# Two hardware loops written out as straight code, spare semaphore increments taken out, and results added straight into the output tensor

## The edit

Both loops are unrolled in Python on all engines, so that every wait compares with a constant. All increments of `tick` go. `fused` is no longer an internal tensor but the output itself: attention stores into it, the indirect adds go to it with a bound, so that rows past the last token are dropped, and the filling of the spare rows and the last copy go.

```diff
-def rsqrt_steps(nc, g, tick, rstd, mv, var_eps, half, pool, count):
-    g.sem_inc(tick, 1)
+def rsqrt_steps(nc, g, rstd, mv, var_eps, half, pool, count):
     nc.gpsimd.tensor_scalar(var_eps, mv, EPS, None, ALU.add).then_inc(pool, 1)
...
# encoder and attention, on every engine (13 turns, 5 batches):
             for R in (R_AHEAD, R_FIRST, R_SECOND):
                 steps(R, 0)
-            with pe.Fori(0, LOOPS) as it:
+            for it in range(LOOPS):
                 steps(R_LOOP, it)
...
# tick, for instance in the encoder's spill (SP) and in attention (PE):
                     for g in range(3):
-                        sp.sem_inc(tick, 1)
                         sp.wait_ge(stacked[s][g], per_turn(R, it, 192, 192))
-                sp.sem_inc(tick, 1)
                 await_step(sp, R, it, "dve", ("qk", s, 2), now)
...
-                        if i == 4:
-                            pe.sem_inc(tick, 1)
                         bank = 0 if i < 2 else 1
...
                             if p == 0:
-                                pe.sem_inc(tick, 1)
                                 await_step(pe, R, it, "dve", ("v", 4), now)
...
# end of the encoder:
-            sp.dma_start(fused[B * N:B * N + BLOCK, :].rearrange("(p i) d -> p i d", i=4), empty[:, :, 0:D]).then_inc(filled, 16)
...
# experts:
-            flat = lambda t: t.rearrange("r d -> (r d)").rearrange("(p f) -> p f", p=P)
-            sp.dma_start(flat(out_dram[0:B * N, :]), flat(fused[0:B * N, :])).then_inc(stored, 16)
-            sp.wait_ge(stored, 16)
...
                         g.indirect_dma_start(fused, bass.IndirectOffsetOnAxis(ap=ids[:, n, i:i + 1], axis=0),
-                                             y[n % 2][:, i, :], None, compute_op=ALU.add).then_inc(scattered[n % 2], 16)
+                                             y[n % 2][:, i, :], None, bounds_check=B * N - 1, oob_is_err=False,
+                                             compute_op=ALU.add).then_inc(scattered[n % 2], 16)
...
-    fused = internal("fused", [B * N + BLOCK, D])
+    fused = out.rearrange("b n d -> (b n) d")
```

More of the change, by code:

```diff
@@ L243, with encoder_phase @@
     closes = staticmethod(last_part)
-def encoder_phase(nc, dram, tokens, table, slots_in, fused):
+def encoder_phase(nc, dram, tokens, table, slots_in):
     TURNS = LAYERS * B // 2
@@ L313, in encoder_phase @@
         stacked = [[sem(f"stacked{s}_{g}") for g in range(3)] for s in range(2)]
-        ones_set, tick, made, lane_in, blank, filled = (sem(n) for n in ("ones_set", "tick", "made", "lane_in", "blank", "filled"))
+        ones_set, made, lane_in, blank, filled = (sem(n) for n in ("ones_set", "made", "lane_in", "blank", "filled"))
         h_dram = tokens[0:B * N, :].rearrange("(b n) d -> b n d", n=N)[:, IMG:N, :].rearrange(
@@ L523, in steps @@
                         sc.wait_ge(act, R.done(it, "act", step, now + 1))
-                        sc.sem_inc(tick, 1)
                         for r in range(2):
@@ L548, in _ @@
                 steps(R, 0)
-            with sc.Fori(0, LOOPS) as it:
+            for it in range(LOOPS):
                 steps(R_LOOP, it)
@@ L575, in moments @@
                     link(last)
-                    v.sem_inc(tick, 1)
                     for i in range(4):
@@ L691, in _ @@
                 steps(R, 0)
-            with v.Fori(0, LOOPS) as it:
+            for it in range(LOOPS):
                 steps(R_LOOP, it)
@@ L726, in steps @@
                         g.wait_ge(tok_dve, 4 + 3 * IT)
-                        rsqrt_steps(nc, g, tick, rstd[0:IR, :], mv[0:IR, :, 1], var_eps[0:IR, :], half[0:IR, :], tok_pool, 1)
+                        rsqrt_steps(nc, g, rstd[0:IR, :], mv[0:IR, :, 1], var_eps[0:IR, :], half[0:IR, :], tok_pool, 1)
                     elif kind == "words":
@@ L753, in steps @@
                         g.wait_ge(ln, R.done(it, "ln", step, now + 1))
-                        rsqrt_steps(nc, g, tick, rstd[:, :], mv[:, :, 1], var_eps[:, :], half[:, :], pool,
+                        rsqrt_steps(nc, g, rstd[:, :], mv[:, :, 1], var_eps[:, :], half[:, :], pool,
                                     R.done(it, "pool", step, now + 1) - 1)
@@ L784, in _ @@
                 steps(R, 0)
-            with g.Fori(0, LOOPS) as it:
+            for it in range(LOOPS):
                 steps(R_LOOP, it)
@@ L960, in _ @@
                 steps(R, 0)
-            with sp.Fori(0, LOOPS) as it:
+            for it in range(LOOPS):
                 steps(R_LOOP, it)
@@ L972, in _ @@
             sp.wait_ge(made, 16 * 7)
-            sp.wait_ge(filled, 16 * (NBLOCKS + 1))
+            sp.wait_ge(filled, 16 * NBLOCKS)
             for s in range(2):
@@ L1175, in attention_phase @@
         max_in = [sem(f"max_in{g}") for g in range(GROUPS)]
-        rst, pool_res, tick = sem("rst"), sem("pool_res"), sem("tick")
+        rst, pool_res = sem("rst"), sem("pool_res")
         route, rst2, route_in, route_set, scattered = (sem(n) for n in ("route", "rst2", "route_in", "route_set", "scattered"))
@@ L1283, in steps @@
                         g.wait_ge(ln, per_batch(R, it, 15, BASE + 15 + 10))
-                        rsqrt_steps(nc, g, tick, rstd[:, :], mv[:, :, 1], var_eps[:, :], half[:, :], rst,
+                        rsqrt_steps(nc, g, rstd[:, :], mv[:, :, 1], var_eps[:, :], half[:, :], rst,
                                     per_batch(R, it, 2, BASE + 2 + 1))
@@ L1295, in steps @@
                         await_step(g, R, it, "route", ("r", "stats"), now)
-                        rsqrt_steps(nc, g, tick, rstd2[:, :], mv2[:, :, 1], var_eps2[:, :], half[:, :], rst2,
+                        rsqrt_steps(nc, g, rstd2[:, :], mv2[:, :, 1], var_eps2[:, :], half[:, :], rst2,
                                     per_batch(R, it, 2, 1 - 2))
@@ L1810, in added, with blocks_phase @@
         return {"mm": {"t": 1, "up": 1, "down": 1}, "act": {"up": 1, "hi": 1}, "dve": {"t": 2, "down": 2, "lo": 1}}[name].get(step[0], 0)
-def blocks_phase(nc, dram, table_dram, slots_in, fused, which, mine, out_dram):
+def blocks_phase(nc, dram, table_dram, slots_in, fused, which, mine):
     R = Region(Blocks, [], blocks_steps(), {n: 0 for n in Blocks.names}, 0, range(BUFFERS))
@@ L1835, in blocks_phase @@
         ring = [ctx.enter_context(nc.psum_tensor(f"m_ring{i}", [P, 512], F32)) for i in range(BUFFERS)]
-        fixed_in, mm, act, dve, shared, stored = (sem(n) for n in ("fixed_in", "mm", "act", "dve", "shared", "stored"))
+        fixed_in, mm, act, dve, shared = (sem(n) for n in ("fixed_in", "mm", "act", "dve", "shared"))
         scattered = [sem(f"scattered{k}") for k in range(2)]
@@ L1962, in build @@
     tokens = internal("tokens", [(B + 1) * N, D])
-    fused = internal("fused", [B * N + BLOCK, D])
+    fused = out.rearrange("b n d -> (b n) d")
     table = internal("expert_table", [EXPERTS * P, ROW])
     slots_in = internal("slots_in", [NBLOCKS * BLOCK, XW])
-    encoder_phase(nc, dram, tokens, table, slots_in, fused)
+    encoder_phase(nc, dram, tokens, table, slots_in)
     with ExitStack() as ctx:
@@ L1970, in build @@
         attention_phase(nc, dram, tokens, fused, slots_in, which, mine)
-        blocks_phase(nc, dram, table, slots_in, fused, which, mine, out.rearrange("b n d -> (b n) d"))
+        blocks_phase(nc, dram, table, slots_in, fused, which, mine)
 def kernel(**inputs):
```

## The program it belongs to

```python
h = tok(x)                                    # 8 x 49 patches: projection, layernorm
h = concat([h, txt(x_txt)], axis=1)           # 8 x 512 words: 4 encoder layers, 12 heads of 16, FF 768
h = h + attn(layernorm(h))                    # 12 heads of 64, 561 x 561, the diagonal masked
h = h + ffn(layernorm(h))                     # top 2 of 8 experts per token, 192 -> 768 -> 192, gelu

# attn: softmax(q k^T * scale, diagonal at -987654321) v, then W_out
# ffn:  out[t] = sum over the token's two experts of share * (gelu(x w_up + b_up) w_down + b_down)
```

## The kernel as it stood

| what | value |
|---|---|
| median of 3 runs | 4164.06 us (4157.66 to 4174.01) |
| profiled execution, time | 4161.31 us |
| profiled execution, span | 4159.6 us |
| PE busy | 3763.3 us, 90% of the span, 21662 instructions |
| DVE busy | 2357.1 us, 57% |
| ACT busy | 2112.2 us, 51% |
| POOL busy | 1132.8 us, 27% |
| mean granted TensorE clock | 0.95 of full |
| instruction queues (q8, q14) | 1.93 MB and 0.70 MB |

### Profiler output for the unedited kernel

One profiled execution on the slowest core, in us unless ns is written; L12 is line 12 of the kernel. 1 busy time (PEld: TensorE's weight loads), 2 busy tenths in 40 slices (PEclk: granted clock), 3 DMA queues, 4 the chain that ended last, 5 costly groups with the idle time before them and its releaser, 6 DMA issues. The chain is left out here.

```text
span 4159.6 us, 65381 instructions
## 1 busy us (share of the span) xinstructions
PE 3763.3 (90%) x21662; PEld 2485.8 (60%) x21662; DVE 2357.1 (57%) x4409; ACT 2112.2 (51%) x3234; POOL 1132.8 (27%) x1036
## 2 busy tenths in 40 slices
PE   4899999999999999999985899999999999939998
PEld 3355555555555555555543667666666666628887
DVE  6566666666666666666652546465564655634443
ACT  0555545455554545455541575675665756613332
POOL 5133323233332323323232010102111021034444
PEclk7899999999999999999987899999999999979999
DMA  7342333424333333423326111111111111115664
GB/s 172 96 119 85 102 106 89 117 75 119 92 105 90 96 111 84 126 75 111 96 79 212 42 28 34 37 32 39 35 32 36 32 39 34 26 74 140 149 141 108
DMA packets 237691, 355.05 MB, mean 85 GB/s; under 512 B 40208, under 2 KB 138528, under 8 KB 234000
## 3 DMA queue, kind: packets, MB, share of 16 engines
q1 hardware_dynamic: 213344, 294.23, 24.9%
q0 software_dynamic: 23376, 57.40, 6.2%
q10 hardware_dynamic: 768, 0.79, 0.1%
HBM read 225.70 MB, written 112.63 MB: 81 GB/s over the span
## 5 line engine op out<-in xcount | busy, mean ns | idle before, releaser
L643 DVE TENSOR_REDUCE mx<-ring 128x2 f32<-128x1024 f32 x768 | 919.6, 1222 | 502.1 <-PE ring L406 498.2
L535 ACT ACTIVATE probs<-ring 128x1024 f32<-128x1024 f32 x768 | 767.7, 1025 | 413.9 <-PE ring L419 412.8
L1734 DVE TENSOR_REDUCE a_nmx<-a_ring 128x1 f32<-128x561 f32 (+1 forms) x480 | 344.3, 736 | 198.1 <-PE a_ring L1392 102.1
L1453 ACT ACTIVATE a_ring<-a_ring,a_nmx 128x561 f32<-128x561 f32 (+1 forms) x480 | 334.0, 696 | 216.9 <-DVE a_nmx L1734 215.6
L406 PE MATMUL ring<-k_stack,q_stack 48*128 48x512 f32 x1536 | 359.9, 481 | 63.4 <-ACT probs L535 22.9
L419 PE MATMUL ring<-q_stack,k_stack 64*128 64x512 f32 x1536 | 362.7, 489 | 53.3 <-DVE mx L643 39.7
L1292 POOL TENSOR_SCALAR_AFFINE_SELECT a_probs<-a_probs 128x256 f32<-128x256 f32 (+1 forms) x240 | 95.4, 397 | 1131.2 <-ACT a_probs L1489 1085.3
L433 PE MATMUL acc<-probs,vals 128*32 128x512 f32 x3072 | 396.6, 637 | 1.3 <-ACT probs L535 1.3
L1489 ACT ACTIVATE a_probs<-a_ring 128x561 f32<-128x561 f32 (+1 forms) x480 | 287.5, 637 | 175.1 <-PE a_ring L1392 172.2
L1392 PE MATMUL a_ring<-a_k_hh,a_q_hl 128*128 128x256 f32 (+1 forms) x960 | 312.3, 340 | 23.6 <-DVE a_q_hl L1714 11.4
L419 PEld LDWEIGHTS ring<-q_stack,k_stack 64*128 64x128 f32 x1536 | 142.6, 189 | 287.6 <-DVE mx L643 101.4
(11 more groups left out here) (231 smaller groups left out, 6916.7 us busy)
## 6 DMA issues: line engine op xcount, KB each, us to landing
q_stack<-qk_scratch SPq DMA_DIRECT2D x576, 64.0 KB, 2.3
k_stack<-qk_scratch SPq DMA_DIRECT2D x576, 64.0 KB, 2.4
qk_scratch<-qk_hi SPq DMA_DIRECT2D x32, 768.0 KB, 3.6
qk_scratch<-qk_lo SPq DMA_DIRECT2D x32, 768.0 KB, 5.1
a_q_hm<-a_q_hl SPq DMA_DIRECT2D x48, 280.5 KB
a_k_hh<-a_k_hh SPq DMA_DIRECT2D x48, 280.5 KB
tokens<-h_out SPq DMA_DIRECT2D x33, 384.0 KB, 2.7
h_in<-tokens SPq DMA_DIRECT2D x32, 384.0 KB, 4.0
```

Of the source, the lines that this page charges most:

```text
L535: nc.scalar.activation(probs[n % 2][:, pair:pair + 2, x // 2, :], buf[:, :, :], ACT.Exp, scale=DK ** -0.5).then_inc(act, 1)
L643: nc.vector.tensor_reduce(mx[s][:, i, :].rearrange("p (r t) -> p r t", r=2)[:, :, t], buf[:, :, :], AX, ALU.max).then_inc(dve, 1)
L1453: nc.scalar.activation(buf, buf, ACT.Exp, bias=nmx[0:r, i, h:h + 1], accum_out=sums[0:r, i, h:h + 1]).then_inc(act, 1)
L1734: nc.vector.tensor_reduce(nmx[0:r, i, h:h + 1], flat(buf)[0:r, 0:N], AX, ALU.max, negate=True).then_inc(dve, 1)
```

## On the chip

New time over old: 0.9869, so faster.

The changed kernel took 4122.1 us (median of five executions) against 4167.96 us before in the same session: 46 us or 1.1% less by the medians. The ratio of the means is 0.9869, 95% interval 0.982 to 0.9919; it lies lower because one execution was much shorter than the others. The forecast was 4100 us within 4058 to 4136. The five executions of the one program do not lie close together: 4073.53 us once, and 4120.43 to 4123.02 us four times.

A forecast was written before the change was run, and what follows sets the result against it. The prediction took TensorE, busy for 90% of the span, to bound all three stages. Copy 12, attention 20 and encoder 32 sum to 64 us: 4164 - 64 = 4100 us, range 4058 to 4136.

The forecast's parts named there:

- The copy: End of kernel: the copy starts only after the last indirect add lands; removing its bare 12.7 us saves about 12 us.
- Attention: Attention's loop over five batches: 3 us at line 1364 for the branch, 1 us at line 1412; 5 x 4 = 20 us.
- The encoder: Encoder's loop: straight code ran 2.7% faster, about 46 us of some 1,730 us; about two thirds taken, 32 us.
- its doubt: Encoder: stretches compared are not whole turns, and the lower clock may come from waits that stay; hence 32 us, not 46.
- The increments: Removed SP, GpSimd or VectorE instructions are worth little by themselves; attention's line 1412, with an increment between waits, lost 1 us five times.
- The way to the other side: Written-out loops: TensorE stands 5 us in each of 18 turns for instructions, 90 us, giving 4190 us; slower chance 0.03.

## Looking back

### Why the sum came near and its terms did not

The main cause of the measured 46 us is that attention's loop no longer goes back: with attention's loop and increments alone put back into the changed kernel it took 4153.4 instead of 4121.9 us, and with attention's loop alone written out in the kernel before it took 22 us less. Between the profiles of the first pair 27.4 us lie in attention. The rest of the 46 us is the copy at the end (11 us when it alone was taken out) and the increments (16 us when all of them were put back). The encoder's loop, 13 of the 18 turns written out, gave nothing: written out alone it took 4167.7 against 4166.7 us. The parts measured one by one, 22 + 11 + 16 + 0 = 49 us, come to about the whole; they are medians of different sessions, good to a few us.

**The copy: right.** The prediction took 12 us for a copy that lies bare behind the last indirect add. From the end of TensorE's last matmul to the end of the span it was 19.8 us and is 9.5 us: 10.3 us, and 11 us in the run of this part alone. The bound on the adds did not hold the end up.

**Attention: right place, wrong size, one wrong half.** The prediction counted five turns at 3 us for the loop's branch and 1 us for an increment, 20 us. A turn lost more, but in another way. The timeline of TensorE before, where the loop goes back (start, us, what, idle before):

```profile
2825.51 0.69 PE L1412 MATMUL a_acc<-a_probs,a_vals 128*64 128x305 f32 x4
2829.20 1.21 PE L1364 MATMUL a_ring<-a_xT,a_wqk 96*128 96x256 f32 x2 [3.01 <-issue]
```

and the same place in the changed kernel (the execution of 4122 us):

```profile
2821.70 0.90 PE L1378 MATMUL a_acc<-a_probs,a_vals 128*64 128x256 f32 x6
2822.53 4.05 PE L1334 MATMUL a_ring<-a_xT,a_wqk 96*128 96x256 f32 x16
```

TensorE stood 3.0 us, and from 2828.4 to 2835.2 us its clock was 0.50; 6.0 us of that it was busy, which cost about 3.0 us more. The increments add 0.5 us, and the batch falls from 174.2 to 167.6 us. It happened four times, since a loop of five turns goes back four times: 4 x 6.6 = 26 us. The prediction missed the clock that a stand costs afterwards, and it counted one turn too many. The 1 us at the matmuls of attention's values was not an increment: without the increments the same 5.1 us in 1000 are charged to GpSimd's mask on the probabilities, and so they are in the kernel before with attention's loop alone written out, which has the increments. Why the one profile charged them to nothing is open.

The Trainium skill, page "Runtime: NRT & Kernel Launch", section "Instruction fetch mechanics", says that a taken branch to code outside the small window of fetched instructions stalls the engine until that code has been fetched. The four stands of about 3 us at the first matmul of attention's loop body, gone in the straight code, agree; that they are a fetch is not shown by any run.

**The encoder: the step that failed.** The prediction compared one straight turn (5.51 matmuls per us, clock 1.00) with the loop's (5.36 at 0.96), put the 2.7% down to the loop, and took 32 us. Three measurements show that this was stretches at low clock and not the loop. With the encoder's loop alone written out its turns took 133.1 us, like the loop's. The straight turn that the prediction looked at took 129.3 us in that one profile, and 133.0 to 133.3 us in the four other profiles of kernels with the same steps and increments there. And the changed kernel itself has both: 129.7 us a turn with 3.4 us at clock 0.50, and 133.1 us a turn with 10.2 us at 0.50, in two executions of one program. Thirteen to fourteen turns at 3.4 us are the 45 to 48 us between its executions of 4073 and 4122 us, and eight of the nine executions that were timed took 4120 to 4129 us. What the prediction itself named as its doubt, that the lower clock may come from something that stays, was the case in part: it stays in nearly all executions, but no run shows what it comes from.

That the loop's branch costs the encoder nothing is seen in the timeline before, at the start of a loop turn:

```profile
624.07 0.49 PE L398 MATMUL ring<-wv,hT_hi 128*128 128x192 f32 x2
624.39 1.04 PE L386 MATMUL ring<-ident,h_in 128*128 128x128 f32 x8
```

There is no idle time before the first transposes, and no wait of TensorE in the whole loop (358 to 1950 us) is longer than 0.9 us.
**The increments: worth more, and elsewhere.** The prediction held that instructions of engines other than TensorE are worth little, and gave the increments 5 us inside attention's term. All of them together were worth 16 us. Between two profiles, of 4137.0 us with them and 4119.7 us without, 10.7 us lie ahead of attention, 3.4 us in its batches and 3.2 us behind them. The first part stands in the encoder's last turn and the passage to attention, where the same matmuls keep TensorE busy 7.6 us longer at a clock of 0.86 instead of 0.89. In the encoder all increments stand in the streams of other engines; how they bring TensorE's clock down in that passage stays open; the encoder's ordinary turns took 133.1 us with and without them.

**The way to the other side did not come.** The prediction's strongest way to a slower kernel was that TensorE would stand 5 us in each of the 18 written-out turns for instructions that have not yet arrived. Straight code made the streams longer (the instruction queues moved 2.82 + 0.76 MB instead of 1.93 + 0.70 MB), but the longest wait of TensorE was 0.9 us in the encoder's turns (300 to 1960 us) and 1.3 us in attention (2500 to 3500 us).

So the forecast fell within its range partly by luck: a sum of 64 us met a gain of 46 us by errors that moved against each other: the copy 12 for about 11, attention 20 for 22 to 27, the encoder 32 for 0, and the increments, beyond the 5 us counted with attention, 0 for 13 (what the other parts leave of the 46) to 16.

### What to carry to other kernels

The way back of a loop can cost a stand and the low clock behind it (3.0 and about 3.0 us in attention) or nothing (the encoder): look at the first instruction of the loop's body, and price the stretch at 0.50 along with the stand. Before a faster stretch of a profile is put down to the code in it, compare the granted clock of the two stretches, and see whether the same code has the other length elsewhere. And where executions of one program fall into groups, a single profile tells of one group; the median may be of the other.

### What the runs showed of the hardware that was not expected

- A turn of the encoder took 133.1 us in the loop with increments, straight with increments, and straight without them; other lengths of the same work were 129.7 us (with 3.4 us at clock 0.50), 129.3 us with increments and 128.7 us without, both with no stretch at 0.50. Loop or straight code, increments or none did not change the 133.1 us, while the stretches at clock 0.50 returned at the same place of every turn (26 and 94 us into it before, 28 and 92 us in the changed kernel's longer execution).
- The Trainium skill, page "TensorE: Matmul & The Clock Gate", section "Loop structure matters more than you think", says that the loop nest decides whether matmuls run at the high clock. The trace agrees only in part: one program with one order of matmuls ran 133.1 us a turn at 0.96 in one execution and 129.7 us at 0.99 in another.
- TensorE was 95% busy in both cases, so that busy share did not tell the two apart; the granted clock did. The low stretches of the encoder came without any long stand: no wait of TensorE there was over 0.9 us.
